# First attention: each high and low part of queries and keys read once, its second copy made by GpSimd

**Profile.** How to read it: one execution, slowest core, us unless ns; L and a number is a source line. 1 busy time by engine, 2 the same in 40 slices (tenths; PEclk the granted TensorE clock), 3 DMA queues, 4 the chain that set the end, 5 groups by cost and what they waited for, 6 DMA issues and landing times. The chain is left out here.

```text
span 4100.7 us, 95092 instructions
## 1 busy us (share of the span) xinstructions
PE 3759.6 (92%) x33688; PEld 2828.8 (69%) x33716; DVE 2971.6 (72%) x5605; ACT 2543.1 (62%) x4612; POOL 966.0 (24%) x1390
## 2 busy tenths in 40 slices
PE   8999799999999989996999999999999996885995
PEld 4667577777777767774666666666666664664884
DVE  6665699999999963336888888888888884775234
ACT  3334688888888852225777777777777774433331
POOL 3223000000000000004444444444444441000245
PEclk9999899999999989997999999999999998996997
DMA  4555664655556423549999999999999994424468
GB/s 164 177 174 182 167 167 125 160 135 151 144 141 158 126 91 126 190 155 277 325 324 328 321 323 322 328 326 322 321 323 329 333 326 129 147 98 140 147 229 328
DMA packets 383956, 899.95 MB, mean 219 GB/s; under 512 B 68866, under 2 KB 138370, under 8 KB 383362
## 3 DMA queue, kind: packets, MB, share of 16 engines
q1 hardware_dynamic: 310114, 593.44, 44.8%
q0 software_dynamic: 71648, 297.32, 23.2%
q10 hardware_dynamic: 1728, 3.15, 0.2%
HBM read 504.06 MB, written 389.60 MB: 218 GB/s over the span
## 5 line engine op out<-in xcount | busy, mean ns | idle before, releaser
L1484 DVE CUSTOM_DVE_ANT_0 ab_scores<-ab_scores,ab_added 128x1024 f32<-128x1024 f32 x512 | 630.1, 1231 | 248.6 <-PE ab_scores L1564 206.7
L953 DVE CUSTOM_DVE_ANT_0 aa_scores<-aa_scores,aa_added 128x1024 f32<-128x1024 f32 x512 | 629.9, 1230 | 92.7 <-PE aa_scores L1016 92.2
L920 ACT ACTIVATE aa_prob<-aa_scores,aa_negmax 128x1024 f32<-128x1024 f32 x512 | 571.3, 1116 | 152.2 <-DVE aa_negmax L953 141.7
L1421 ACT ACTIVATE ab_prob<-ab_scores,ab_negmax 128x1024 f32<-128x1024 f32 x512 | 570.7, 1115 | 111.6 <-DVE ab_negmax L1484 97.6
L1544 PE MATMUL ab_bank<-ab_ident,ab_prob 128*128 128x128 f32 x4096 | 620.0, 274 | 12.5 <-DVE ab_u_sb L1471 2.3
L1552 PE MATMUL ab_bank<-ab_r,ab_q 128*128 128x384 f32 (+2 forms) x1152 | 518.4, 459 | 82.8 <-DVE ab_r L1453 22.6
L1544 PEld LDWEIGHTS ab_bank<-ab_ident,ab_prob 128*128 128x128 f32 x4096 | 500.8, 141 | 131.0 <-DVE ab_u_sb L1471 31.7
L1027 PE MATMUL aa_bank<-aa_ident,aa_prob 128*128 128x128 f32 x4096 | 533.7, 273 | 1.0 <-DVE aa_probT L970 1.0
L1027 PEld LDWEIGHTS aa_bank<-aa_ident,aa_prob 128*128 128x128 f32 x4096 | 479.9, 141 | 72.3 <-issue 2.3
L1269 POOL DMA_DIRECT2D ab_added<-position_scores x512 | 274.5, 536 | 732.1 <-DMA position_scores<-ab_u_sb 541.1
L1397 ACT ACTIVATE ab_probT<-ab_bank 128x512 f32<-128x512 f32 x512 | 304.8, 595 | 151.6 <-PE ab_bank L1544 148.0
(11 more groups left out here) (279 smaller groups left out, 6229.2 us busy)
## 6 DMA issues: line engine op xcount, KB each, us to landing
position_scores<-ab_u_sb SPq DMA_DIRECT2D x512, 132.0 KB, 5.7
aa_added<-prior_bias SPq DMA_DIRECT2D x128, 512.0 KB, 3.6
ab_added<-position_scores POOLq DMA_DIRECT2D x128, 512.0 KB, 8.0
position_scores<-ab_u_sb SPq DMA_DIRECT2D x512, 116.0 KB, 4.7
ab_added<-position_scores POOLq DMA_DIRECT2D x128, 448.0 KB, 6.0
position_scores<-ab_u_sb SPq DMA_DIRECT2D x512, 100.0 KB, 4.2
ab_added<-position_scores POOLq DMA_DIRECT2D x128, 384.0 KB, 5.4
position_scores<-ab_u_sb SPq DMA_DIRECT2D x512, 84.0 KB, 3.7
```

Of the source, the lines that this page charges most:

```text
L920: act.activation(prob[u % NP][:, :], scores[u % 2][:, :], ACT.Exp, bias=negmax[:, u % 4:u % 4 + 1], scale=-1.0, accum_out=den[:, tt % 2, h ...
L953: dve.tensor_tensor_reduce(out=dst[:, :], in0=dst[:, :], in1=added[tt % NADD][:, :], scale=-SCALE, scalar=3e38, op0=ALU.add, op1=ALU.min, ...
L1421: act.activation(prob[u % NP][:, :], scores[u % 2][:, :], ACT.Exp, bias=negmax[:, u % 4:u % 4 + 1], scale=-1.0, accum_out=den[:, tt % 2, h ...
L1484: dve.tensor_tensor_reduce(out=dst[:, :], in0=dst[:, :], in1=added[u % NADD][:, :], scale=-SCALE, scalar=3e38, op0=ALU.add, op1=ALU.min, a ...
```

**Starting point.**

| what | value |
|---|---|
| times of 3 runs | 4100.97, 4102.34, 4097.41 us |
| the profiled execution | 4102.67 us, span 4100.7 us, mean granted clock 0.964 |
| busy over the span | PE 3759.6 us (92%), DVE 2971.6 (72%), ACT 2543.1 (62%), POOL 966.0 (24%) |
| block aa, first and last score matmul | start at 425.8 and 1488.2 us |
| 410 to 420 us | PE 0.00 us busy, PEclk 0.59, DMA share 0.41 |
| 420 to 430 us | PE 1.19 us busy, PEclk 0.50, DMA share 1.03, 245 GB/s |
| 430 to 440 us | PE 4.22 us busy, PEclk 0.50, DMA share 1.05, 220 GB/s |
| 440 to 450 us | PE 9.38 us busy, PEclk 0.71 |
| 700 to 1300 us | of 600 us: PE 598.97 busy, DVE 559.42, ACT 512.22, POOL 0.00; DMA share 0.55, 144 GB/s |

**Computes.**

```python
# B, S, D = 4, 1024, 512; H = 16 heads of DH = 32
def cond(x, ...):                                  # the first attention
    Q, K, V = proj(Wq, bq), proj(Wk, bk), proj(Wv, bv)
    scores = einsum('bhqd,bhkd->bhqk', Q, K) / sqrt(DH)
    dense  = softmax(scores + lam * prior_bias) @ V
    sparse = softmax over 32 named keys of each query, @ V
    out = where(lam >= 1, sparse, dense)           # per batch
    return out @ Wo.T + bo
x = x + attn(cond(x, ...))       # attn: the second attention, with relative positions
x = x + ffn(cond2(x, ...))       # adapter and layer norm, then routed experts (2 of 8)
```

**Change tried.** Each of the four parts of a group is loaded once, all 4 heads of it in one load, into its first group of rows; 4 loads or 2 MB for a group. GpSimd waits for all four, and then copies one head of one part at a time (32 rows x 1024) into the second group of rows: 16 copies for a group, ordered by head, with a wait for each copy's end. The product of a head waits for the four copies of that head. The first group is no longer loaded head by head. The second attention already has its queries and keys loaded and copied in this way.

```diff
--- before.py
+++ after.py
@@ -775,6 +775,15 @@
             n -= 1
         return n // 2, n % 2
 
+    def first_rows(keys, half):
+
+        g = half if keys else 2 * half
+        return slice(g * DH, (g + 1) * DH)
+
+    def again_rows(keys, half):
+        g = 2 + half if keys else 2 * half + 1
+        return slice(g * DH, (g + 1) * DH)
+
     def steps(last):
         return range(ROT + LAG, NU + LAG + HG + 1 if last else NU + ROT + LAG)
 
@@ -798,8 +807,8 @@
         oT = m.ps("oT", [P, 512])
         passed = io["passed"]
         consts, primed = m.sem("consts"), m.sem("primed")
-        first_loaded = [m.sem(f"first_loaded{h}") for h in range(HG)]
         in_loaded = [m.sem(f"in_loaded{s}") for s in range(2)]
+        spread_done = [m.sem(f"spread_done{s}") for s in range(2)]
         values_loaded = [m.sem(f"values_loaded{s}") for s in range(2)]
         slot_done = [m.sem(f"slot_done{s}") for s in range(2)]
         add_loaded = [m.sem(f"add_loaded{i}") for i in range(NADD)]
@@ -819,6 +828,21 @@
                     pool.sem_inc(sem, ONE)
                 pool.sem_inc(primed, 1)
 
+                def spread(s, before):
+
+                    pool.wait_ge(in_loaded[s], before * 64 + 64)
+                    pool.sem_inc(passed)
+                    for n in range(16):
+                        h, keys, half = n // 4, n // 2 % 2, n % 2
+                        x = (k4 if keys else q4)[s]
+                        pool.tensor_copy(x[again_rows(keys, half), h, :],
+                                         x[first_rows(keys, half), h, :].bitcast(F32)).then_inc(spread_done[s], 1)
+                        pool.wait_ge(spread_done[s], before * 16 + n + 1)
+                        pool.sem_inc(passed)
+
+                for i in range(NI):
+                    spread(i % 2, i // 2)
+
             @block.sync
             def _(sp):
 
@@ -826,15 +850,11 @@
                     sp.dma_start(added[tt % NADD][:, :], bias_d[it + tt // NT, parts(HG * tt)[1] * P:][:P])\
                         .then_inc(add_loaded[tt % NADD], 16)
 
-                def load_queries(s, i, g):
-                    sp.dma_start(q4[s][g * DH:(g + 1) * DH, :, :].bitcast(F32),
-                                 q_d[(0, 0, 1, 1)[g], i, :, :].rearrange("(h d) n -> d h n", h=HG))\
-                        .then_inc(in_loaded[s], 16)
-
-                def load_keys(s, i, g):
-                    sp.dma_start(k4[s][g * DH:(g + 1) * DH, :, :].bitcast(F32),
-                                 k_d[(0, 1, 0, 1)[g], i, :, :].rearrange("(h d) n -> d h n", h=HG))\
-                        .then_inc(in_loaded[s], 16)
+                def load_part(s, i, n):
+
+                    dst, d = (q4, q_d) if n < 2 else (k4, k_d)
+                    sp.dma_start(dst[s][first_rows(n // 2, n % 2), :, :].bitcast(F32),
+                                 d[n % 2, i, :, :].rearrange("(h d) n -> d h n", h=HG)).then_inc(in_loaded[s], 16)
 
                 def load_values(s, i):
                     sp.dma_start(v[s][:, :, :], v_d[i, :, :].rearrange("(t p) c -> p t c", p=P))\
@@ -849,8 +869,7 @@
                     if n == 4:
                         load_values(s, i)
                     else:
-                        for part in (2 * n % 4, 2 * n % 4 + 1):
-                            (load_queries if n < 2 else load_keys)(s, i, part)
+                        load_part(s, i, n)
 
                 def store_o(it, g):
                     s = g % 2
@@ -871,16 +890,10 @@
                     if t == 3 and tt > NQ:
                         store_o(it, g - 1)
 
-                for h in range(HG):
-                    for g in range(4):
-                        rows = slice(g * DH, (g + 1) * DH)
-                        sp.dma_start(q4[0][rows, h, :].bitcast(F32),
-                                     q_d[(0, 0, 1, 1)[g], 0, h * DH:(h + 1) * DH, :]).then_inc(first_loaded[h], 16)
-                        sp.dma_start(k4[0][rows, h, :].bitcast(F32),
-                                     k_d[(0, 1, 0, 1)[g], 0, h * DH:(h + 1) * DH, :]).then_inc(first_loaded[h], 16)
-                    if h == 0:
-                        load_bias(0, 0)
-                        sp.dma_start(ident[:, :], io["ident"]).then_inc(consts, 16)
+                for n in range(4):
+                    load_part(0, 0, n)
+                load_bias(0, 0)
+                sp.dma_start(ident[:, :], io["ident"]).then_inc(consts, 16)
                 load_values(0, 0)
                 for tt in range(1, NADD - 1):
                     load_bias(0, tt)
@@ -1002,13 +1015,10 @@
             @block.tensor
             def _(pe):
 
-                def product(it, u, first=False):
+                def product(it, u):
                     s, t, h, tt = parts(u)
-                    if first and u < HG:
-                        pe.wait_ge(first_loaded[h], 16 * 8)
-                    elif u % GU == 0:
-                        n = passes(it, u // GU) + s
-                        pe.wait_ge(in_loaded[s], n * (16 * 8))
+                    if u % GU < HG:
+                        pe.wait_ge(spread_done[s], passes(it, u // GU) * 16 + 4 * (h + 1))
                     if u >= 2:
                         pe.wait_ge(probs_ready, it * NU + (u - 1))
                     query = q4[s][:, h, t * P:(t + 1) * P]
@@ -1047,10 +1057,10 @@
                         pe.transpose(oT[:, 256:384], rden_wide[:, tt % 2, :, :].rearrange("p h d -> p (h d)"),
                                      ident[:, :]).then_inc(o_ready, 1)
 
-                def step(it, u, first=False, last=False):
+                def step(it, u, last=False):
                     x = u - LAG
                     if u < NU or not last:
-                        product(it, u, first)
+                        product(it, u)
                     if x >= 0 and (x < NU or not last):
                         pe.wait_ge(probs_ready, it * NU + (x + 1))
                         for half in range(2):
@@ -1061,7 +1071,7 @@
                 pe.wait_ge(primed, 1)
                 pe.wait_ge(consts, 16)
                 for u in range(ROT + LAG):
-                    step(0, u, first=True)
+                    step(0, u)
                 for it in range(B - 1):
                     for u in steps(False):
                         step(it, u)
```

**Predicted.** TensorE was taken to bound the first attention, except at its start, where it is idle. The later groups were to change nothing and the start to add 10 us: 4101 + 10 = 4111 us, range 4105 to 4117 us.

**Outcome.** The edit hardly moved the run time (+0.32%).

The changed kernel takes 4113.84 us (median of 9 runs, 4111.66 to 4121.44) against 4100.97 us (median of 9 runs, 4097.41 to 4110.48) for the kernel before: a ratio of 1.0032 with a 95% interval of 1.0023 to 1.0041, some 13 us slower. The profiled execution took 4112.22 us, with a span of 4110.6 us and a mean granted clock of 0.964, the same clock as before.

The account below looks back on a forecast made before the run.

Parts of the forecast that it names:

- Halved transfers bring nothing: Fifteen later groups of the first attention: halving their transfers removes nothing from the path, since TensorE never waits for a load.
- GpSimd's copies fit in time: Later groups: 16 copies, one per 1.30 us, take 21 us, beginning some 37 us into a group of about 66 us.
- The start: Start of the first attention: head 3 is released at about 450 us, 10 us later, and TensorE can't win it back.
- The way out that the prediction named: Block start: loads land near 425 us, head 3 released at 445 us, clock back earlier; loss 3 to 5 us, time 4105 us.
- GpSimd's copies don't slow VectorE: First attention: VectorE, 93% busy, isn't slowed; its largest operation takes 1231 ns beside such copies, 1230 ns without.
- TensorE alone set the pace: First attention, 700 to 1300 us: TensorE is the bound, busy 598.97 of 600 us.

**Why the prediction was right in its total and wrong in one step.**

The changed kernel took 4113.84 us against 4100.97 us, 13 us more, and the loss has two main parts. At the start of the first attention the product of the first head waits for 2 MB and four of GpSimd's copies instead of 1 MB, and the block is 8.0 us late from its 9th head-tile unit on. In the later groups (a group is 4 heads in eight tiles of 128 queries, 66 us long) GpSimd's copies hold up a small copy of VectorE from SBUF to SBUF; this costs 5.9 us of the 6.8 us lost there, and the other 0.9 us have a cause that stays open. In the profiles the first attention is 14.8 us longer in all. The forecast was 4111 us, from 10 us at the start and nothing elsewhere. That the total came out near has luck in it: a start forecast 2 us too dear stood in for part of a loss of 6.8 us that was left out.

- **Halved transfers bring nothing.** Right. The rate of the block's transfers fell from 144 to 112 GB/s, and the tiles that end before GpSimd's copies begin take the same time to 0.01 us, but for 0.06 us more in the first tile of a group.
- **GpSimd's copies fit in time.** Right. They run from 39 to 58 us into a group of 66 us, and only the first four heads of the whole block wait for one, with TensorE at half clock (0.50 from 430 to 450 us).
- **The start.** Right in its mechanism, 10 us forecast and 8.0 measured (8.6 at its fourth head). The loads took 12.1 us, where 10 to 12 were forecast; the copies came 1.20 us apart, not 1.30 as in the second attention, so that a head is released every 4.8 us and not 5.2. The way out that the prediction named, loads that land sooner and a clock that comes back earlier, didn't come: from 440 to 450 us the granted clock was 0.50, and 0.71 before. With the first group alone loaded as before, its fourth head started 23.9 us after the first load instead of 31.2, and the kernel took 4107.87 us where the kernel before took 4103.28 us in the same series of runs.
- **GpSimd's copies don't slow VectorE.** Wrong, and this is the step that failed. The prediction had compared VectorE's largest operation in the second attention, where GpSimd makes such copies (1231 ns), with the first (1230 ns), and took the equality for the whole engine. That operation did stay as it was, at 1228 ns. But once in each tile VectorE copies the reciprocals of four softmax sums into 128 columns. Of these 128 copies 30 met a GpSimd copy, and each ended 0.07 to 0.09 us after it, up to 1.04 us long instead of 0.23. They add 13.2 us to VectorE, of which some 6 come through to the end; part is won back soon after, as in the tile that follows the copies (8.09 us instead of 8.21). Nor did TensorE alone set the pace, as the prediction had it from its 598.97 busy us in 600: with the reciprocals written straight to 128 columns, which takes VectorE 0.54 us more in each tile, a tile was 0.27 us longer even without GpSimd's copies. The trace of the kernel before had the warning, in two lines of its groups, of the second attention and of the first (busy us, mean ns, idle before):

```profile
L1504 DVE COPY ab_rden_wide<-ab_rden 128x128 f32<-128x128 f32 x128 | 37.6, 294 | 4.4
...
L978 DVE COPY aa_rden_wide<-aa_rden 128x128 f32<-128x128 f32 x128 | 29.0, 227 | 4.4
```

The same copy takes 294 ns on average in the second attention, beside GpSimd's work, and 227 ns in the first, without it. A comparison of the largest operation alone can't show this. The timeline of that trace even has the wait itself, in 14 of the 128 copies; this is one of them (start us, us):

```profile
1954.18 1.03 POOL L1281 CAST ab_k<-ab_k 32x1024 fp32r<-32x1024 f32 x1
...
1954.23 1.06 DVE L1504 COPY ab_rden_wide<-ab_rden 128x128 f32<-128x128 f32 x1
```

GpSimd's copy ends at 1955.21 us and VectorE's at 1955.29 us.

That VectorE's small copy is the cause, and not the traffic of GpSimd's copies in general, is shown by a pair of kernels without it: with the reciprocals written straight to 128 columns, groups take 68.08 us with GpSimd's copies and 68.09 us without them. That GpSimd's copies are what it waits for is shown by leaving them out from the third group on: the two slow tiles of a group fall back from 8.54 and 8.41 us to 8.21 and 8.25, and the first attention from its 9th unit on takes 5.0 us less. The kernel then takes 4109.85 us, and what it is over the kernel before (4103.28 us in that series) is mostly the start. The 0.06 us of the first tile of a group, 0.9 us in all, stays even then, and its cause is open.

The Trainium skill, on the page "SBUF — State Buffer" under "SBUF: two separate sides", says that VectorE and GpSimd share one pair of ports as "an exclusive lock", held for a whole instruction, and under "Who interferes with whom" that copies of VectorE can enter the mode that takes it, while an operation with at most one SBUF input outside that mode does not contend. The traces here agree in both: the copy from SBUF to SBUF waited for the end of GpSimd's instruction 30 times out of 30, and the addition, which reads one operand from PSUM (1230 ns before, 1228 after), and the copies out of PSUM (685 and 684 ns) never did.

**What to carry to other kernels.**

Before work is given to an idle GpSimd, list every VectorE instruction of that stretch and compare each shape's mean with a stretch where GpSimd works, not the costliest one alone: here a copy of 0.23 us carried the whole conflict and 5.9 of the 14.8 us that the first attention lost. A cheap second copy needs its source first, so at the start of a block, where nothing hides it, finer pieces straight from memory were 8 us faster. The first group can keep them while later groups take the copies, though here that kernel, too, was slower than the one before (4107.87 against 4103.28 us). Fewer bytes are worth nothing where no engine waits for a transfer, as in the later groups here (144 GB/s before, 112 after).

**What the hardware showed that was not expected.**

A VectorE copy of 128 columns from SBUF to SBUF that starts during a GpSimd copy of 1.03 us ended 0.07 to 0.09 us after GpSimd's end, 30 times of 30 in the changed kernel and whatever its own start; GpSimd's next copy, which starts 0.17 us after the end of the last, wasn't delayed by it. With the first group alone loaded as before, one that started only 0.03 us before GpSimd's end took its usual 0.23 us. The one that starts first isn't held up: in the second attention of the kernel before, seven such copies of VectorE that began up to 0.22 us ahead of a GpSimd copy all took 0.23 us, and GpSimd's took up to 1.12 us. VectorE's reciprocal is dear by the column: 0.17 us for 4 columns and 0.94 us for 128, against 0.23 us to copy 128. So taking the reciprocals first and widening them after was right here, and the shortcut cost 32.5 us in the kernel before (4135.79 against 4103.28 us). The Trainium skill, on the page "VectorE: DVE Perf Modes" under "First, the fixed hardware budget", says that reciprocal runs as an iterative division with a repeat count of 8. No run here shows the repeat count; the price seen here is (942 - 168) / 124 = 6.2 ns a column.
